# Cross-attention and expert FFN: q, k and v projected in column strips into fp16 high and low rows, with no trips through DRAM

### What does this kernel compute?

```python
def attention(x, y):                       # 16 heads of 8
    q, k, v = x @ wq.T, y @ wk.T, y @ wv.T
    q = q.reshape(b, h, s, hd)             # NOT a transpose: 8 tokens of 128 channels make a head's 128 rows of 8
    k = k.reshape(b, h, s_kv, hd)
    v = v.reshape(b, h, s_kv, hd)
    scores = einsum('bhqd,bhkd->bhqk', q, k) / sqrt(hd)
    scores = where(triu(ones((s, s_kv)), k=1), -inf, scores)
    ctx = einsum('bhqk,bhkd->bhqd', softmax(scores), v)
    return ctx.reshape(b, s, h * hd) @ wproj.T

x = x + attention(layernorm(x), ctx_1024)
x = x + ffn(layernorm(x))   # 32 experts of width 64, top 8 of the best 2 of 4 groups, and a shared expert
```

### Which lines change?

q, k and v are no longer written to DRAM. For each chunk of 8 channels, four float32 matmuls write the four 32-partition strips of one PSUM tile, one strip for each batch of the half (for q: its 8 columns of tokens for 16 heads). The stationary operand `wpad` holds the chunk's weights four times, as 32 columns, for k and v with signs. A piece is four to six chunks in one PSUM bank: 20 pieces, 10 for each half. ACT scales a piece into fp16 and DVE forms the rest, by a factor per partition that leaves high or low rows in each block of 8 partitions. A strip of 32 rows thus carries all products of the high and low halves of q and k. The scores of four batches are one fp16 matmul of 128 rows against a block-diagonal `KZ` (128 x 4 x 77), whose strips four DMAs from SBUF to SBUF fill. v is turned by matmuls with a selecting matrix, and has two parts instead of three. The second half's pieces are projected in the first 7 steps. A maximum over the partitions of all weights and the context sets the scales. The low halves of the expert weights are all made on GpSimd, the high halves in steps 3 to 6, and the shared FFN unit comes first.

```diff
--- before.py
+++ after.py
...
+VC = 2 * HD + 1
+QUAD = 32
+GROUPS = P // QUAD
...
+def pieces():
+    def of(kind, hf, banks):
+        n = PER_BANK[kind]
+        return [(kind, hf, n * u, min(n, C - n * u), bank) for u, bank in enumerate(banks)]
+    k0, v0, q0 = of("k", 0, (0, 1, 2)), of("v", 0, (4, 5, 7)), of("q", 0, (3, 5, 7, 0))
+    first = k0 + v0[:1] + q0 + v0[1:]
+    return first + of("k", 1, (7,) * 3) + of("q", 1, (7,) * 4) + of("v", 1, (7,) * 3)
+PIECES = pieces()
+def last_piece(kind, hf):
+    return max(i for i, x in enumerate(PIECES) if x[:2] == (kind, hf))
...
+        def piece_of(i):
+            kind, hf, first, n, bank = PIECES[i]
+            if kind == "q":
+                src = ps[:, bank, :].rearrange("p (c x) -> p c x", c=PER_BANK["q"])
+                tmp = high[:, i % RING, :].rearrange("p (c x) -> p c x", c=PER_BANK["q"])
+                return kind, src, tmp, QF[:, hf, first:first + n]
+            src = ps[:, bank, 0:SKV * n].rearrange("p (c r) -> p c r", c=n)
+            tmp = high[:, i % RING, 0:SKV * n].rearrange("p (c r) -> p c r", c=n)
+            dst = KF if kind == "k" else VF
+            return kind, src, tmp, dst[:, hf].rearrange("p (r c) -> p c r", c=C)[:, first:first + n]
...
+        FILL = {0: FIRST, 0.5: FIRST + 1, 1: FIRST + 2, 1.5: "x", 2: FIRST + 3, 2.5: FIRST + 4, 3: FIRST + 5, 4: FIRST + 6,
+                4.5: FIRST + 7, 5: FIRST + 8, 6: FIRST + 9, 6.5: "v0", 7: "v1"}
...
-            sp.dma_start(vd.rearrange("b e c n -> (e c) b n"), VT[:, :]).then_inc(v_dram, 16)
             def spread_keys(hf):
-                sp.wait_ge(k_dram[hf], 16)
-                for i in range(PARTS):
-                    sp.dma_start(KS[PARTS * HD * i:PARTS * HD * (i + 1), hf].rearrange("p c n -> p (c n)"),
-                                 kd[hf].rearrange("a e c n -> e a (c n)")).then_inc(k_spread[hf], 16)
-            def store_queries(hf):
-                sp.wait_ge(q_split, hf + 1)
-                sp.dma_start(qd[hf].rearrange("a e c n -> (e c) a n"), QT[:, hf]).then_inc(q_dram, 16)
-            def spread_queries(hf):
-                sp.wait_ge(q_dram, 16 * (hf + 1))
-                sp.dma_start(QS[:, hf].rearrange("p c n -> p (c n)"),
-                             qd[hf].rearrange("a e c n -> (a e) (c n)").unsqueeze(1)
-                             .broadcast_to([PARTS * HD, PARTS, C * TOK])).then_inc(q_spread[hf], 16)
+                sp.wait_ge(piece_ready, last_piece("k", hf) + 1)
+                sp.wait_ge(kz_zero, 1)
+                for g in range(GROUPS):
+                    sp.dma_start(KZ[QUAD * g:QUAD * (g + 1), hf, g, :], KF[QUAD * g:QUAD * (g + 1), hf, :]).then_inc(k_quads[hf], 16)
             spread_keys(0)
-            store_queries(0)
-            sp.wait_ge(v_dram, 16)
-            sp.dma_start(VS, vd.rearrange("b e c n -> (b e) c n")).then_inc(v_spread, 16)
-            spread_keys(1)
-            spread_queries(0)
-            store_queries(1)
-            spread_queries(1)
             sp.dma_start(gw[:, :], gwT).then_inc(s_gw, 16)
             sp.dma_start(gb[:, :], gbias.partition_broadcast(P)).then_inc(s_gw, 16)
             sp.dma_start(sel[:, :, :], csel).then_inc(s_gw, 16)
-            sp.wait_ge(v_ordered, 1)
             sp.dma_start(eds[:, :, :], ed).then_inc(s_ed, 16)
+            spread_keys(1)
...
+                return nc.scalar.mul(
+                    wpad[:, kind].rearrange("p c (x e) -> p c x e", e=HD)[:, :, blocks],
+                    wat[:, kind].rearrange("p (c e) -> p c e", c=C).unsqueeze(2).broadcast_to([P, C, n, HD]), sign)
+            def high_half(i):
+                kind, src, tmp, _ = piece_of(i)
+                act.wait_ge(piece_psum, i + 1)
+                if i >= RING:
+                    act.wait_ge(piece_ready, i - RING + 1)
+                nc.scalar.activation(tmp, src, ACT.Copy, scale=fac[:, KIND[kind]:KIND[kind] + 1]).then_inc(piece_high, 1)
...
+            act.wait_ge(s_ctx, 32)
+            widen(1, slice(0, 4, 3), 1.0)
+            widen(1, slice(1, 3), -1.0).then_inc(wpad_ready, 1)
+            widen(2, slice(0, 4, 2), -1.0)
+            widen(2, slice(1, 4, 2), 1.0).then_inc(wpad_ready, 1)
+            widen(0, slice(0, 4), 1.0).then_inc(wpad_ready, 1)
...
+            act.wait_ge(fac_ready, 1)
+            for i in range(4):
+                high_half(i)
+            act.wait_ge(xnT_psum, 1)
+            nc.scalar.copy(xnT[:, 0], ps[:, 6, :]).then_inc(xnT_ready, 1)
+            for i in range(4, 8):
+                high_half(i)
             magnitudes(0, s_eg)
-            magnitudes(1, s_eu)
-            act.wait_ge(v_spread, 16)
-            nc.scalar.copy(VR[:, :].rearrange("p (r c) -> p r c", c=C), VS.rearrange("p c r -> p r c")).then_inc(v_ordered, 1)
-            rows_turned(1)
-            act.wait_ge(k_spread[0], 16 * PARTS)
-            key_order([2, 3])
-            act.wait_ge(wfac_ready, 1)
-            for f in range(W_EARLY):
-                weights_high(f)
+            high_half(8)
+            high_half(9)
             act.wait_ge(consts_set, 1)
+            act.wait_ge(escale_ready, 1)
             exps(0)
             exps(1)
+            magnitudes(1, s_eu)
             for t in range(NT):
...
+            def low_half(i):
+                kind, src, tmp, dst = piece_of(i)
+                v.wait_ge(piece_high, i + 1)
+                nc.vector.scalar_tensor_tensor(out=dst, in0=src, scalar=flow[:, KIND[kind]:KIND[kind] + 1], in1=tmp,
+                                               op0=ALU.mult, op1=ALU.subtract).then_inc(piece_ready, 1)
...
+            def factors():
+                v.wait_ge(aall_ready, 1)
+                nc.vector.tensor_scalar(bound[:, 0:1], aall[:, 0:1], float(P), None, ALU.mult)
+                yield from after(nc.vector.tensor_scalar(bound[:, 1:3], aall[:, 1:3], aall[:, 3:4], float(P), ALU.mult, ALU.mult))
+                yield from after(nc.vector.tensor_scalar(bound[:, :], bound[:, :], 2.0 ** -20, None, ALU.max))
+                yield from after(nc.vector.tensor_scalar(bound[:, :].bitcast(I32), bound[:, :].bitcast(I32), 0x7F800000, None,
+                                                         ALU.bitwise_and))
+                yield from after(nc.vector.reciprocal(fac[:, :], bound[:, :]))
+                i = nc.vector.tensor_scalar(fac[:, :], fac[:, :], HEADROOM, None, ALU.mult)
+                i.then_inc(fac_ready, 1)
+                yield
+                v.wait_ge(fac_ready, 1)
+                v.wait_ge(s_cf, 16)
...
+            def filled(at):
+                what = FILL.get(at)
+                if isinstance(what, int):
+                    low_half(what)
+                elif what == "x":
+                    v.wait_ge(xnT_psum, 2)
+                    nc.vector.tensor_copy(xnT[:, 1], ps[:, MISC, :]).then_inc(xnT_ready, 1)
+                elif what:
+                    values_copied(1, int(what[1]))
+            magnitudes()
+            rows = rows_norm(0)
+            some_of(rows, 3)
+            all_of(factors())
+            all_of(rows)
+            for i in range(8):
+                low_half(i)
+            all_of(backward())
             norm = rows_norm(1)
-            beside(keys_split(), norm)
-            beside(queries_split(0), norm)
-            all_of(norm)
-            weight_factors()
-            v.wait_ge(k_spread[0], 16 * PARTS)
-            key_order([0, 1])
-            together(values_high(0), values_high(1))
+            some_of(norm, 4)
             all_of(shift(0))
+            low_half(8)
+            low_half(9)
             all_of(shift(1))
-            all_of(queries_split(1))
+            some_of(norm, 4)
+            for k in range(2):
+                values_copied(0, k)
             all_of(shift(2))
             stage = post(0)
             for t in range(NT):
                 n = 0 if t <= POST[0]["proj"] else PER_OP if t < POST[0]["logits"] + 1 else PER_OP_END
                 if t >= 2:
-                    if t == 2:
-                        v.wait_ge(q_dram, 32)
                     beside(divide(t - 2), stage, n)
+                if t:
+                    filled(t - 1)
                 if t + 3 < NT:
                     beside(shift(t + 3), stage, n)
+                if t == 0:
+                    all_of(norm)
+                filled(t - 0.5)
                 now[0] = t - 0.25
                 if t < LOW_ACT:
                     evacuate_low(t, v, nc.vector.tensor_copy)
-                if 0 <= t - WLOW0 < WLV:
...
+            def project(i):
+                kind, hf, first, n, bank = PIECES[i]
+                m = P if kind == "q" else SKV
+                for c in range(first, first + n):
+                    for g in range(GROUPS):
+                        o = ps[QUAD * g:QUAD * (g + 1), bank, m * (c - first):m * (c - first + 1)]
+                        if kind == "q":
+                            o = o.rearrange("p (x n) -> p x n", n=NH)
```

(197 more changed lines are left out.)

183 lines of the change are left out of this document (63 added, 120 removed).

### What does the profiler show before the change?

One profiled execution on the slowest core, in us unless ns is written; L12 is line 12 of the kernel. 1 busy time (PEld: TensorE's weight loads), 2 busy tenths in 40 slices (PEclk: granted clock), 3 DMA queues, 4 the chain that ended last, 5 costly groups with the idle time before them and its releaser, 6 DMA issues.

```text
span 203.1 us, 3376 instructions
## 1 busy us (share of the span) xinstructions
PE 151.7 (75%) x1264; PEld 114.0 (56%) x1264; DVE 143.3 (71%) x360; ACT 94.7 (47%) x129; POOL 42.9 (21%) x41
## 2 busy tenths in 40 slices
PE   0453004555796976996487799999999999999992
PEld 0240004244695766995375377767666666777661
DVE  0486554449999999899949858777798555666561
ACT  2129004884699995894434522236423332222220
POOL 1000000119978557696200000000000000000000
PEclk9999555555588555698555999999999999999997
DMA  6967857500389200120000120000000100000001
GB/s 152 299 248 184 179 141 156 139 10 0 113 178 243 87 3 0 55 53 0 5 0 0 55 52 0 3 0 2 0 3 0 52 0 3 2 0 0 5 0 52
DMA packets 7641, 12.55 MB, mean 62 GB/s; under 512 B 3976, under 2 KB 5768, under 8 KB 6952
## 3 DMA queue, kind: packets, MB, share of 16 engines
q1 hardware_dynamic: 7176, 11.49, 21.6%
q10 hardware_dynamic: 448, 0.84, 1.6%
HBM read 9.71 MB, written 2.62 MB: 61 GB/s over the span
## 4 chain that ended last, share of the span: by engine, by line
PE 54%; DVE 24%; DMA 14%; issue 5%; ACT 1%; SPq 0%; ACTq 0%
PE ps L982 15%; PE ps L957 7%; PE ps L959 7%; PE ps L958 7%; DMA QS<-qd 6%; DMA qd<-QT 5%; DVE wl L618 4%; PE ps L880 4%; DVE mx L582 4%; PE ps L970 3%; DMA x_sb<-x 3%; PE ps L896 2%; PE ps L866 2%; DVE Sm L583 2%; PE ps L862 1%
## 5 line engine op out<-in xcount | busy, mean ns | idle before, releaser
L494 ACT ACTIVATE egu<-ps,winv 128x512 f32<-128x512 f32 x34 | 23.4, 688 | 50.8 <-PE ps L959 50.7
L799 DVE SCALAR_TENSOR_TENSOR egu<-ps,winv,egu 128x512 f32<-128x512 f32 x34 | 25.4, 748 | 19.2 <-ACT egu L494 19.2
L982 PEld LDWEIGHTS ps<-eds,egu 128*128 128x128 f32 x272 | 35.4, 192 | 6.2 <-DVE egu L807 1.6
L982 PE MATMUL ps<-eds,egu 128*128 128x128 f32 x272 | 36.3, 276 | 0.5 <-DVE egu L807 0.5
L957 PE MATMUL ps<-xh,wh 128*128 128x512 f16 x68 | 26.1, 384 | 0.0
L958 PE MATMUL ps<-xl,wh 128*128 128x512 f16 x68 | 26.0, 383 | 0.0
L959 PE MATMUL ps<-xh,wl 128*128 128x512 f16 x68 | 26.0, 383 | 0.0
L359 POOL TENSOR_TENSOR Pl<-KS,Ph 128x616 f16<-128x616 f32 x16 | 22.0, 1377 | 14.2 <-ACT KS L403 13.5
L807 DVE TENSOR_TENSOR egu<-egu,ps 128x512 f32<-128x512 f32 x32 | 21.9, 684 | 1.1 <-PE ps L970 0.3
L402 ACT ACTIVATE Ph<-Sm,bias 128x616 f16<-128x616 f32 x16 | 13.1, 818 | 10.0 <-DVE Sm L583 10.0
L880 PE MATMUL ps<-ch,Ph 128*77 128x128 f16 x128 | 14.1, 276 | 4.4 <-POOL Pl L359 1.9
(11 more groups left out here) (116 smaller groups left out, 238.9 us busy)
## 6 DMA issues: line engine op xcount, KB each, us to landing
QS<-qd SPq DMA_DIRECT2D x2, 1152.0 KB
KS<-kd SPq DMA_DIRECT2D x6, 231.0 KB
egu<-eg SPq DMA_DIRECT2D x1, 1088.0 KB, 7.6
egu<-eu SPq DMA_DIRECT2D x1, 1088.0 KB, 9.6
eds<-ed SPq DMA_DIRECT2D x1, 1088.0 KB, 11.8
qd<-QT SPq DMA_DIRECT2D x2, 384.0 KB, 6.4
x_sb<-x SPq DMA_DIRECT2D x4, 128.0 KB, 5.4
od<-QT SPq DMA_DIRECT2D x2, 256.0 KB, 2.0
```

The lines of the kernel that those rows point to most:

```text
L494: nc.scalar.activation(sg[:, n % 2], ps[:, n % 2, :], ACT.Silu, scale=winv[:, 0:1]).then_inc(silu_ready, 1)
L799: i = nc.vector.scalar_tensor_tensor(out=up_dst[:, m % 2], in0=ps[:, 2 + m % 2, :], scalar=winv[:, 1:2], in1=sg[:, m % 2], op0=ALU.mult, o ...
L982: last = mm(ps[:, 6, P * r:P * (r + 1)], hw[:, n % 2, P * r:P * (r + 1)], eds[:, u], start=(at == 0 and r == 0), stop=(at == UNITS - 1 and ...
```

### What were the times without the change?

| | before |
|---|---|
| time, median of 3 | 202.85 us (202.84 to 203.63) |
| the profiled execution: its time, its span | 204.91 us, 203.1 us |
| PE busy | 151.7 us (75%) |
| DVE busy | 143.3 us (71%) |
| ACT busy | 94.7 us (47%) |
| POOL busy | 42.9 us (21%) |

### What did the forecast say?

The time ends at the last FFN unit; the change acts ahead, on q's 22 us DMA chain before the scores and on the steps, where DVE was fullest. 202.85 - 13 - 2 gives about 188 us, range 178 to 202.

### What happened to the run time?

New time over old: 1.068, so slower.

| | before | after |
|---|---|---|
| time, median | 203.24 us (202.84 to 205.54, 4 runs) | 217.83 us (216.57 to 218.12, 4 runs) |
| ratio after/before | | 1.068, 95% interval 1.059 to 1.077 |
| span of the profiled execution | 203.1 us | 216.1 us |
| PE, DVE, ACT, POOL busy | 151.7, 143.3, 94.7, 42.9 us | 158.4, 154.1, 96.2, 46.1 us |

The kernel became 14.6 us slower. The spans differ by 13.0 us, and all of that lies ahead of the FFN units, as the starts of the same work in the two traces show. "Turn t" is PE's transposes of step t, of the probabilities' high and low halves.

A forecast was written before the change was run, and what follows sets the result against it.

The forecast's parts named there:

- The two DMAs of q, 22 us, leave, and the first scores come 13 us earlier: Ahead of the scores: q's DRAM round trip goes, projections in strips replace it; first scores at about 29 us, from 42.2.
- the scale factors: Ahead of the first scores: named with x's layernorm and the pieces' order in reaching about 29 us, given no separate time.
- The strips overlap about twofold: Projections on PE: the first half's q, k and v take 12 to 15 us instead of some 31 us one after another.
- The steps take 2 us less: The 16 steps, 68.6 us before: DVE loses more work than it gets, score matmuls lose three quarters of weight loads; 2 us less.
- 9.0 us of low halves of expert weights out: DVE in the steps: the low halves of the expert weights leave it, 9.0 us less work.
- about 8 us of pieces in: DVE in the steps: ten pieces and the copies of v come back to it, about 8 us.
- If slower, then because the strips run one after another and fill PE: 215 us: First seven steps: serial projections, 31 us, make PE the limit; steps 88 us, end near 215 us; chance of slower 0.09.
- The FFN units are the same work: End of the kernel: the 34 FFN units on PE, from 110.8 us on, stay the same work after the change.

### Why was the prediction wrong?

The forecast was 188 us (178 to 202); the kernel took 217.8 us, where it had taken 203.2 us.

**The main cause.** The ten pieces of q, k and v of the second half, which the change projects and splits during the first seven steps, cost far more than the 10 us gained ahead of the first scores. With these pieces left out the kernel took 204.4 us, and with GpSimd's all-reduce in step 2 left out as well, 198.3 us against 217.4 us with the pieces and without that all-reduce: 19.1 us for the pieces. Every piece goes through one PSUM bank, from PE to ACT to DVE, before PE may write the next, and PE's own transposes stand behind that wait in its program. Between the transposes of step 0 and those of step 8 the changed kernel took 50.2 us, the one before 31.1 us; in these 50.2 us PE was idle for 17.2 us, and each of its idle times ended at a copy of such a piece. No run gave the pieces a second bank or another place in the order of the engines, so the share of each of these two is not shown.

**"The two DMAs of q, 22 us, leave, and the first scores come 13 us earlier."** The mechanism was right. They came 10.2 us earlier in the trace, at 32.0 us instead of the forecast 29. Five profiles of kernels with all the same work ahead of them have them between 28.6 and 30.3 us, so a part of the 3 us is the chance of one profile. The term without a price was the maximum over the partitions that sets the scales: the forecast named the scale factors among its terms and no more. GpSimd stood 9.4 us ahead of it with its data there, and DVE waited 8.5 us for it. With that maximum replaced by a copy as well as the one in step 2, the first scores began at 24.2 us and the kernel took 211.0 us, against 217.4 us with only the one in step 2 replaced. The Trainium skill, GPSIMD Engine Reference, section "Instruction dispatch", says that the first call to a freshly loaded kernel of GpSimd pays about 6 us for loading code. This agrees with the 5.9 us of idle time ahead of the second all-reduce (the maximum in step 2), whose own work took 0.37 us. Ahead of the first one it was 6.8 to 10.2 us.

**"The strips overlap about twofold."** They overlap more. A q piece of 32 instructions of 128 columns took 1.08 us at full clock, 0.034 us each, against the 0.111 us of the down product's instructions of the same number of columns: a factor of 3.3. The Trainium skill, TensorE: Matmul & The Clock Gate, section "Measured speedup vs the span model", has 2.38 times for three column tiles. The trace goes the same way with 3.3 for four; no run here has three.

**"The steps take 2 us less."** This is the step that failed. It added up DVE's work: 9.0 us of low halves of expert weights out, about 8 us of pieces in. The 8 us was itself too small, since it priced every copy by one that writes side by side: a k or v low half takes 2.2 us, not 0.7. With these halves written side by side the kernel took 209.0 us, 8.8 us less. But a right sum would not have been enough. Between 66 and 82 us DVE was busy 10.79 us, where it had been 15.73 us, and the steps there were longer, not shorter. The new work is a chain, for a piece of k or v PE 1.0 us (1.8 us at the 0.50 clock), ACT 0.7 us, DVE 2.2 us, three engines taking turns, set into the fixed order of engines that already hand the steps to each other. From step 0 to step 8 it cost 19.2 us over before instead of the forecast gain of 2 us over all steps: its price is the length of the chain and the waits at each place, not the busy time of the fullest engine.

**"If slower, then because the strips run one after another and fill PE: 215 us."** The time came out near that, for another reason. With the pieces projected but never copied, the kernel took 206.3 us (one run 202.8 us), 0 to 2 us above the 204.4 us without pieces; with copies alone and no projections 210.6 us, 6.2 us above. Some 5 to 7 us more appeared only when both were there and waited for each other. PE had room for the columns as long as nothing waited for their copies.

**Not thought of: the all-reduce in step 2.** Before, that maximum stood at 20.6 us, where GpSimd had nothing else to do. The change put it between the low halves of steps 2 and 3, where GpSimd stood still for 14 us. It cost 6.2 us with the pieces gone, and only some 0.5 to 2.4 us with them, as the pieces' chain held PE meanwhile. Whoever mends the pieces will meet it next.

**"The FFN units are the same work."** Right: in the two profiles their first down product and the end both moved by 13.0 us.

### What carries over to other kernels?

Work that is moved into a loop is priced by its chain, not by its engines' sums: follow one item through every engine and buffer, ask what stands behind each wait in the program of the engine that waits, and count the turns that one buffer forces. Price a copy by a row with the same way of writing, not only with the same number of elements. Where the profile calls the idle time ahead of an instruction "issue", look in the program at what it waits for before calling it unexplained. An all-reduce on GpSimd belongs where GpSimd has nothing to do, before as well as after it.

### What was not expected of the hardware?

- The distance between written elements alone sets DVE's time here: 462 fp16 results for each partition took 2.2 us with 16 elements (32 bytes) from one to the next, and 0.69 us side by side. The Trainium skill, SBUF — State Buffer, section "Door 1: The DMA port swizzle", says that SBUF has lines of 16 bytes and that each access that crosses to a new one pays. The two runs agree with it in direction; no run tried another distance.
- Leaving the all-reduce can cost as much as coming to it. After the 0.37 us of the one in step 2, the next ordinary subtraction on GpSimd started 7.8 us later (7.0 us in the run without pieces), though its data were there. The kernel before had the same after its one all-reduce, 6.8 us of "issue" ahead of the first subtraction, at 45.0 us. A cast that stood between the two, at 37.5 us, showed no such "issue". After the first all-reduce of the changed kernel nothing of it shows: the next subtraction came 21 us later, 0.2 us after its data.
- The wait ahead of the first all-reduce differed between the traces of kernels with the same work at the start: 6.8 to 10.2 us of idle time in seven traces. Spans of single profiles are uncertain by some 3 us for that reason, and the comparisons above go by the medians.
